# Per-head matmuls as pairs of array tiles, one bank for transposed x, and loops written out

## What was changed

The key product, the query product and the key-value sums take each head by itself: matmuls with 64 contraction rows (key, query) or 64 stationary columns (key-value sums), in pairs that take the two halves of the array; the key and query products write the two heads of a pair to different banks. phi_k and phi_q are thereby kept with even heads ahead of odd heads, and the scaled phi_q is put back in order when it is cut into high and low parts. Both halves of transposed x go through bank 0, one behind the other; ScalarE normalises a tile one step earlier, between the copies of the halves. The kept sums take 65 columns per head, in two banks. All loops over tiles are written out.

```diff
--- before.py
+++ after.py
...
@@ -142,7 +139,7 @@
         mreg = sb("mreg", [P, C * D])
         m_hi = mreg[:, 0:C * D // 2].bitcast(F16).rearrange("p (c n) -> p c n", c=C)
         m_lo = mreg[:, C * D // 2:].bitcast(F16).rearrange("p (c n) -> p c n", c=C)
-        XNW = C * (P + 1)
+        XNW = C * (P + 2)
         phi1 = [mreg[:, s * D:(s + 1) * D] for s in range(RING)]
         xn1 = [mreg[:, 3 * D + s * XNW:3 * D + (s + 1) * XNW].rearrange("p (c f) -> p c f", c=C)
                for s in range(RING)]
@@ -257,6 +254,12 @@
 
         def bank(b):
             return ps[:, b, :]
+
+        def kp(h):
+            return ps[:, 1 + 2 * h:3 + 2 * h, 0:HALF // 2]
+
+        def kvp(c):
+            return ps[:, 5 + c // CH, (c % CH) * (DH + 1):(c % CH + 1) * (DH + 1)]
 
 
         idx_loaded = sem("idx_loaded")
@@ -347,41 +350,18 @@
 
         def walk1(eng, step, edge):
 
-
-
-            for t in range(P1_FIRST):
+            for t in range(P1_BEFORE):
                 step(Tile(t))
-            with eng.Fori(0, P1_A) as i:
+            for e in range(ET):
                 for u in range(RING):
-                    step(Tile(P1_FIRST + u, i))
-            first = P1_FIRST + RING * P1_A
-
-            def period(e, tile):
-                for u in range(RING):
-                    edge(e, u)
-                    step(tile + u)
-                edge(e, RING)
-
-            def at(e):
-                period(Edges(e), Tile(first + RING * e))
-
-            at(0)
-            at(1)
-            with eng.Fori(1, ET // 2 - 1) as i:
-                for k in range(2):
-                    period(Edges(k, i), Tile(first + RING * k, i * 2))
-            at(ET - 2)
-            at(ET - 1)
-            for t in range(first + RING * ET, NT):
+                    edge(Edges(e), u)
+                    step(Tile(P1_BEFORE + RING * e + u))
+                edge(Edges(e), RING)
+            for t in range(P1_LAST, NT):
                 step(Tile(t))
 
         def walk2(eng, step):
-            for t in range(-2, P2_FIRST):
-                step(Tile(t))
-            with eng.Fori(0, P2_TURNS) as i:
-                for u in range(RING):
-                    step(Tile(P2_FIRST + u, i))
-            for t in range(P2_FIRST + RING * P2_TURNS, NT + 2):
+            for t in range(-2, NT + 2):
                 step(Tile(t))
 
 
...
@@ -655,30 +635,34 @@
                 act.wait_ge(rstd1_ready, count_of(t, 2, 2))
                 wait(act, kv_done, count_of(t - RING, 1, 1))
                 m = mv[t.slot]
-                act.activation(xn1[t.slot][:, :, 0:P], xin[t.slot][:, :].rearrange("p (c f) -> p c f", c=C),
+                act.activation(xn1[t.slot][:, :, 1:P + 1], xin[t.slot][:, :].rearrange("p (c f) -> p c f", c=C),
                                ACT.Identity, bias=m[:, 0:1], scale=m[:, 1:2]).then_inc(xn1_ready, 1)
 
-            def turn(t):
-
-                for h in range(2):
-                    act.wait_ge(x1_turned, count_of(t, 2, h + 1))
-                    wait(act, k_done, count_of(t - 1, 2, h + 1))
-                    act.activation(x1T[:, h * CH:(h + 1) * CH, :].rearrange("p c n -> p (c n)"), bank(h),
-                                   ACT.Copy).then_inc(x1T_ready, 1)
+            def turn(t, h):
+
+                act.wait_ge(x1_turned, count_of(t, 2, h + 1))
+                wait(act, k_done, count_of(t - 1, 2, h + 1))
+                act.activation(x1T[:, h * CH:(h + 1) * CH, :].rearrange("p c n -> p (c n)"), bank(0),
+                               ACT.Copy).then_inc(x1T_ready, 1)
 
             act.wait_ge(prep_dve, PREP_ALL)
             normal(Tile(0))
-            turn(Tile(0))
+            turn(Tile(0), 0)
+            normal(Tile(1))
+            turn(Tile(0), 1)
 
             def step(t):
-                if (t + 1).within(NT):
-                    normal(t + 1)
                 for h in range(2):
                     act.wait_ge(k_done, count_of(t, 2, h + 1))
                     wait(act, phik_ready, count_of(t - 1, 2, h + 1))
-                    negative_exp(ex1[:, h * HALF:(h + 1) * HALF], bank(2 + h), k_neg, kexp_done, count_of(t, 2, h + 1))
+                    negative_exp(ex1[:, h * HALF:(h + 1) * HALF].rearrange("p (i n) -> p i n", i=2), kp(h), k_neg,
+                                 kexp_done, count_of(t, 2, h + 1))
                 if (t + 1).within(NT):
-                    turn(t + 1)
+                    turn(t + 1, 0)
+                if (t + 2).within(NT):
+                    normal(t + 2)
+                if (t + 1).within(NT):
+                    turn(t + 1, 1)
                 if t.base < (P1_ZERO if t.i is None else P1_BEFORE):
                     act.dma_start(agg[bass.ds((t.n * ZSTEP + ZPREP) * P, ZSTEP * P), :]
                                   .rearrange("(p a) d -> p a d", p=P),
...
@@ -761,7 +746,9 @@
                 if n.within(NT):
                     act.wait_ge(a_ready, count_of(n, 1, 1))
                     wait(act, aT_loaded[t.slot], t.turn * 16 + 16)
-                    act.activation(as_[:, 0, :], phi[:, :], ACT.Copy, scale=s_a).then_inc(a_hi, 1)
+                    act.activation(as_[:, 0, :].rearrange("p (c i d) -> p i c d", i=2, d=DH),
+                                   phi[:, :].rearrange("p (i c d) -> p i c d", i=2, d=DH), ACT.Copy, scale=s_a)\
+                        .then_inc(a_hi, 1)
                 if p.within(NT):
                     act.wait_ge(gate_chain, count_of(p, GATE_N, GATE_EXP))
                     act.activation(exb[:, :], exb[:, :], ACT.Exp).then_inc(gate_exp, 1)
@@ -858,24 +845,30 @@
 
             pe.wait_ge(ohT_ready, len(GROUPS))
             pe.wait_ge(prep_dve, PREP_OHN)
-            for b in range(3):
-                pe.matmul(bank(4 + b), zeros[:, 0:P], zeros[:, 0:HALF], start=True, stop=False,
+            for b in range(2):
+                pe.matmul(bank(5 + b), zeros[:, 0:P], zeros[:, 0:HALF], start=True, stop=False,
                           skip_group_check=True)
 
             def turn(t):
                 pe.wait_ge(xn1_ready, count_of(t, 1, 1))
                 for h in range(2):
-                    wait(pe, x1T_ready, count_of(t - 1, 2, h + 1))
+                    wait(pe, x1T_ready, count_of(t, 2, h))
                     for c in range(CH):
-                        mm = pe.transpose(wide(h, P, c), xn1[t.slot][:, h * CH + c, 0:P], ident[:, :])
+                        mm = pe.transpose(wide(0, P, c), xn1[t.slot][:, h * CH + c, 1:P + 1], ident[:, :])
                     mm.then_inc(x1_turned, 1)
+
+            def head_of(t, c, i):
+                at = (c // CH * 2 + i) * CH + c % CH
+                return t[:, at * DH:(at + 1) * DH]
 
             def keyval(t, rows):
                 pe.wait_ge(phik_ready, count_of(t, 2, 2))
                 for c in range(C):
-                    mm = pe.matmul(bank(4 + c // 3)[:, (c % 3) * (P + 1):(c % 3 + 1) * (P + 1)],
-                                   phi1[t.slot][0:rows, c * P:(c + 1) * P], xn1[t.slot][0:rows, c, :],
-                                   start=False, stop=False, skip_group_check=True)
+                    for i in range(2):
+                        mm = pe.matmul(kvp(c)[i * DH:(i + 1) * DH, :],
+                                       head_of(phi1[t.slot], c, i)[0:rows, :],
+                                       xn1[t.slot][0:rows, c, i * (DH + 1):(i + 1) * (DH + 1)],
+                                       start=False, stop=False, skip_group_check=True)
                 mm.then_inc(kv_done, 1)
 
             pe.wait_ge(job_lo, len(JOBS))
@@ -889,8 +882,10 @@
                     pe.wait_ge(x1T_ready, count_of(t, 2, h + 1))
                     wait(pe, phik_ready, count_of(t - 1, 2, h + 1))
                     for c in range(CH):
-                        mm = pe.matmul(wide(2 + h, P, c), x1T[:, h * CH + c, :], wkbd[:, h * CH + c, :],
-                                       start=True, stop=True)
+                        for i in range(2):
+                            rows = slice(i * DH, (i + 1) * DH)
+                            mm = pe.matmul(kp(h)[:, i, c * DH:(c + 1) * DH], x1T[rows, h * CH + c, :],
+                                           wkbd[rows, h * CH + c, rows], start=True, stop=True)
                     mm.then_inc(k_done, 1)
                 if (t + 1).within(NT):
                     turn(t + 1)
@@ -975,13 +970,16 @@
                         pe.wait_ge(wq_split, 2)
                         pe.wait_ge(m_lo_done, 2 * C)
                     pe.wait_ge(xT_loaded, count_of(n, 16, 16))
-                    for h in range(2):
-                        wait(pe, elu_ready, count_of(t, 2, h + 1))
-                        for c in range(CH):
-                            cc = h * CH + c
-                            mm = thrice(wide(2 + h, P, c), xT[:, cc, :], xT[:, C + cc, :], wq_hi[:, cc, :],
-                                        wq_lo[:, cc, :], True, True)
-                        mm.then_inc(q_done, 1)
```

(54 more changed lines are left out.)

## The computation

```python
edge_index = jnp.stack([src, dst])            # 2500 edges
xn = _layernorm(x, axis=-1)
x = x + gnn(xn, edge_index, W, b) + mix(xn[None], Wq, Wk, Wv, Wo)[0]
x = x + ffn(_layernorm(x, axis=-1)[None], w_in, w_out, w1, w2, wg, we, gb, eb)[0]

# mix: 16 heads of 64 columns, Wq, Wk, Wv are (16, 64, 64), S = 10000
q, k, v = [jnp.einsum('bhsd,hde->bhse', x, W) for W in (Wq, Wk, Wv)]
phi_q, phi_k = jax.nn.elu(q) + 1.0, jax.nn.elu(k) + 1.0
kv = jnp.einsum('bhsd,bhse->bhde', phi_k, v)
k_sum = jnp.sum(phi_k, axis=2)
z = jnp.einsum('bhsd,bhd->bhs', phi_q, k_sum)
ctx = jnp.einsum('bhsd,bhde->bhse', phi_q, kv) / (z[..., None] + EPS)
return combined(ctx) @ Wo
```

## The kernel as it stood

| what | value |
| --- | --- |
| median of 3 runs | 2777.83 us |
| profiled execution, its time | 2776.52 us |
| profiled execution, its span | 2774.8 us |
| TensorE busy, matmul records | 2648.6 us (95%), 16454 |
| VectorE busy | 2272.6 us (82%) |
| ScalarE busy | 1273.3 us (46%) |
| GpSimd busy | 382.7 us (14%) |
| TensorE's share of the chain that ended last | 82% |
| instructions | 49611 |

### One profiled run, no edit

One profiled execution on the slowest core, in us unless ns is written; L12 is line 12 of the kernel. 1 busy time (PEld: TensorE's weight loads), 2 busy tenths in 40 slices (PEclk: granted clock), 3 DMA queues, 4 the chain that ended last, 5 costly groups with the idle time before them and its releaser, 6 DMA issues.

```text
span 2774.8 us, 49611 instructions
## 1 busy us (share of the span) xinstructions
PE 2648.6 (95%) x16454; PEld 1643.6 (59%) x16454; DVE 2272.6 (82%) x5164; ACT 1273.3 (46%) x1821; POOL 382.7 (14%) x595
## 2 busy tenths in 40 slices
PE   5899999869999999999999999999999999999997
PEld 4788888735555555555555555555555555555554
DVE  6678888768888888888888888888888888888884
ACT  1688888644344343434344343434343443434341
POOL 2134333101010101101010101101010101011010
PEclk9899999889999999999999999999999999999998
DMA  9985556445656555565656565555656555555641
GB/s 294 362 290 153 153 157 158 139 92 121 152 122 146 127 142 132 132 143 121 151 117 147 125 146 128 139 136 128 145 120 151 121 145 128 143 131 134 143 95 47
DMA packets 736557, 406.15 MB, mean 146 GB/s; under 512 B 678702, under 2 KB 678702, under 8 KB 736376
## 3 DMA queue, kind: packets, MB, share of 16 engines
q1 hardware_dynamic: 720072, 342.59, 51.0%
q10 hardware_dynamic: 10672, 41.94, 3.8%
q0 software_dynamic: 5760, 20.97, 3.3%
HBM read 146.38 MB, written 93.39 MB: 86 GB/s over the span
## 4 chain that ended last, share of the span: by engine, by line
PE 82%; DVE 8%; issue 3%; DMA 3%; ACT 2%; POOL 1%; DVEq 0%; ACTq 0%; SPq 0%; POOLq 0%
PE ps L955 19%; PE ps L957 19%; PE ps L958 19%; PE ps L964 5%; PE ps L965 5%; PE ps L966 5%; DMA agg_rows<-xn,e_idx 2%; PE ps L876 2%; DVE stats L1119 1%; PE ps L1007 1%; PE ps L892 1%; PE ps L991 1%; ACT mreg L649 1%; DVE mreg L1179 1%; PE ps L993 1%
## 5 line engine op out<-in xcount | busy, mean ns | idle before, releaser
L955 PE MATMUL ps<-w_hi,zreg 128*128 128x512 f16 x1264 | 480.7, 380 | 0.0
L957 PE MATMUL ps<-w_lo,zreg 128*128 128x512 f16 x1264 | 479.5, 379 | 0.0
L958 PE MATMUL ps<-w_hi,zreg 128*128 128x512 f16 x1264 | 479.3, 379 | 0.0
L957 PE MATMUL ps<-mreg,zreg 128*128 128x512 f16 x1264 | 479.1, 379 | 0.0
L958 PE MATMUL ps<-mreg,zreg 128*128 128x512 f16 x1264 | 479.1, 379 | 0.0
L955 PE MATMUL ps<-mreg,zreg 128*128 128x512 f16 x1264 | 479.0, 379 | 0.0
L760 ACT ACTIVATE greg<-greg,sc 128x1024 f16<-128x1024 f32 x79 | 90.7, 1148 | 429.6 <-DVE greg L1407 429.6
L602 POOL TENSOR_TENSOR phi<-phi,z 128x1024 f32<-128x1024 f32 x79 | 151.2, 1915 | 858.9 <-DVE z L1396 858.9
L731 ACT ACTIVATE xn<-zreg,mv 128x1024 f32<-128x1024 f32 x79 | 98.0, 1241 | 363.9 <-POOL mv L598 363.9
L767 ACT ACTIVATE exb<-exb 128x73 f32<-128x73 f32 x79 | 21.0, 265 | 467.4 <-DVE exb L1324 467.4
L955 PEld LDWEIGHTS ps<-w_hi,zreg 128*128 128x128 f16 x1264 | 123.8, 98 | 151.4 <-issue 20.9
(11 more groups left out here) (269 smaller groups left out, 5805.8 us busy)
## 6 DMA issues: line engine op xcount, KB each, us to landing
xreg<-in_x_dram SPq DMA_DIRECT2D x156, 512.0 KB, 3.6
greg<-agg_rows SPq DMA_DIRECT2D x78, 512.0 KB, 4.3
out_dram<-zreg SPq DMA_DIRECT2D x78, 512.0 KB, 3.3
agg_rows<-zreg ACTq DMA_DIRECT2D x10, 2048.0 KB, 14.7
agg_rows<-zreg ACTq DMA_DIRECT2D x16, 1024.0 KB, 5.0
zreg<-in_L_gnn_W_dram SPq DMA_DIRECT2D x1, 4096.0 KB, 15.1
agg_rows<-zreg ACTq DMA_DIRECT2D x1, 4096.0 KB, 13.6
zreg<-in_L_mix_Wo_dram SPq DMA_DIRECT2D x2, 1536.0 KB, 9.4
```

What stands on the lines that cost most here:

```text
L955: pe.matmul(bank(4 + h), lhs[:, c, :], u_hi[:, c, cols], start=(quarter == 0 and c == 0), stop=False)
L957: pe.matmul(bank(4 + h), lhs[:, c, :], u_lo[:, c, cols], start=False, stop=False)
L958: mm = pe.matmul(bank(4 + h), lhs[:, C + c, :], u_hi[:, c, cols], start=False, stop=(quarter == 3 and c == C - 1))
```

## A guess before measuring

The prediction took TensorE, closely followed by the ScalarE-VectorE chain, to bound the first pass and TensorE the second. It took 40 us off the first and 16 off the second: 2778 - 40 - 16 = 2722 us, range 2675 to 2790.

## Measured

Change in run time: +8.2%.

The changed kernel takes 3003.49 us (median of 4 runs, 3000.03 to 3014.09) against 2778.13 us before (4 runs, 2777.13 to 2779.56): ratio 1.0817, 95% interval 1.079 to 1.0845. The profiled execution took 3014.09 us, its span is 3012.4 us.

A forecast was written before the change was run, and what follows sets the result against it.

The forecast's parts named there:

- The step that failed: First pass: ScalarE's exponential, copy, normalise, copy at 4.7 us plus tenths for the shared bank, 5.1 us per tile.
- The gain in the first pass: First pass: TensorE no longer the limit, 0.5 us off per tile, times 79, 40 us.
- The key product in pairs: First pass, TensorE: 128 columns of weights still loaded per tile, so only part of a halving, 0.5 us off.
- The sums in pairs: First pass, TensorE: the key-value sums, 1.95 us per tile, halve, 1 us off.
- The query product in pairs: Second pass: perfect pairs save 0.7 us per tile; short instructions and layout changes leave 0.2 us net, 16 us.
- The written-out loops: Loops over tiles: take nothing off, since no gap stands there.
- The way to slower that was named: Second pass: query matmuls at 0.04 us or more, or layout drains, 55 us lost, 2813 us; chance of slower 0.17.

## Looking back

### Why the prediction was wrong

The prediction was 2722 us, range 2675 to 2790, with a chance of 0.78 that it is faster; the change takes 3003.5 us.

**The main cause: a ring of waits between ScalarE and TensorE in the first pass.** Both halves of transposed x go through one bank, so TensorE cannot do the second half before ScalarE has copied the first, which ScalarE does after the exponentials. The key-value sums stand behind those transposes in TensorE's order. ScalarE's normalising needs a slot that these sums must release, and the new order puts the second copy, and with it the second half of the key product, behind the normalising. A tile then takes 8.7 us on average where it took 5.4 before, edge work included, and the first pass ends at 802.1 us instead of 538.8: 263 us lost, against 26 gained behind it. It shows in both directions. With the single bank put into the kernel before and nothing else, it took 2921.7 us (144 more, and ScalarE's wait for the sums went from 49.0 to 115.0 us); with ScalarE's new order too, 2963.5 us (186 more), though neither has a paired matmul or a written-out loop. With ScalarE's order undone in the changed kernel it took 2868.7 us, and with the second bank and the full key product back as well 2745.4 us, 33 us below the kernel before. The new order was never run with two banks, so its cost by itself is open: behind the single bank it was 42 us with whole matmuls and 135 us in the changed kernel, where it also went with a lower clock.

**The step that failed** is the time of a tile in the first pass: ScalarE's order of operations was counted as 4.7 us, with a few tenths for the one bank, 5.1 us in all. Measured were 8.7 us. The step added up ScalarE's busy time and took its waits to be short. The wait for the sums of the tile three back stands in the code in front of the normalising. The kernel before normalised one tile ahead, and the sums it waited for were issued in front of the current key product; moved to two tiles ahead, it waits for sums that TensorE issues only behind the transposes that wait for ScalarE. The profile before showed that wait already, 49.0 us in the first pass; the change made it 236.0 us. ScalarE's own work hardly grew: it is busy for 1281.9 us in all, against 1273.3 before. An engine's sum of durations is the time of a tile only if it waits for no other engine in between.

**The gain in the first pass was too high as well.** The prediction took TensorE as the limit there and counted 40 us for the work taken off it. With the single bank, the new order and the key pairs undone, the paired sums still took 0.8 us per tile off TensorE, and the first pass ended only 8 us earlier. In the tiles ahead of the edge work a tile took 4.40 us in that run and 4.45 us before: from 110 to 160 us the kernel before had TensorE busy for 49.0 of 50 us, but ScalarE for 48.7 too. (TensorE's remaining 4.2 us per tile is a slip besides: 92.4% of 5.6 us less 1.5 us is 3.7; nothing hangs on it.)

**The clock made the loss larger.** The prediction let TensorE's time drop and did not ask what its clock would do. In the kernel before, with the single bank and the new order and so with whole matmuls in the ring, the granted clock was 1.00 (2.4 GHz) from 200 to 700 us. In the changed kernel, with the ring and pairs, it went back and forth between its two levels: 0.60 to 0.76 on average, and the 32 records of the sums took 2.00 us at 1.2 GHz where they take 1.15 at 2.4. Twelve added matmuls of zeros per tile in TensorE's gap raised the mean clock to 0.95 to 0.97 in the stretches from 200 to 600 us, and the kernel went from 3003.5 to 2898.9 us; its first pass ended at 686.8 us instead of 802.1. So at least 105 us of the loss are the clock's. Of the 263 us lost in the first pass these are 115; the other 148 remain with a nearly full clock, and are the ring's; with whole matmuls in it and a full clock it cost 186. The Trainium skill ("TensorE: Matmul & The Clock Gate", section "What's actually happening") says that the array's clock is gated between 1.2 and 2.4 GHz by how busy the array has been; the trace agrees in the two levels. What in the changed kernel let the clock fall is argued and not shown: the pairs leave less work in the ring, but the written-out loops differ too. The busy share of a profile does not settle it, since it grows when the clock falls: the changed kernel was busy for 80% of a stretch at a clock of 0.72, the one with whole matmuls for 69% at 1.00, but the same paired sums last 1.7 times as long at the lower level.

**The key product in pairs gained nothing.** The prediction counted 0.5 us per tile for it. At full clock its 32 records took 2.00 us against 1.95 for 16 before. Each still loads 128 columns of float32 weights, one load every 0.06 us, as fast as the matmuls come, and all its loads took 1.86 us, before as after; those of the sums, 64 columns each, went from 1.87 to 1.01 us. That the loads set the pace and those of the two halves do not overlap would explain both, but no run isolates it.

**The sums in pairs** were counted as halved, 1 us off; measured 1.95 to 1.15 us, 0.8 off. That was nearly right, but off the path, as said above.

**The query product in pairs** was counted at 0.7 us per tile saved and 0.5 lost again to short instructions and changes of the array's layout: 0.2 us net, 16 us in all. It was 0.31 us per tile, and 26 us from the end of the first pass to the end of the kernel. Its 48 matmuls start within 0.68 us where 24 started within 1.28 us. The worry that 48 short matmuls would be limited one by one did not come true: on average one starts every 0.014 us. The Trainium skill ("TensorEngine Tiling (Array Packing)", sections "Theoretical Speedup" and "Key Properties") gives up to 2 times for dimensions of 64 and says that a change of the tiling mode drains the array. The trace agrees with the first for float16: about half the time for the matmuls. It fits the second with a gap of about 0.1 us on each side of them (the last large matmul before them starts at 1502.77 and they start 0.31 us later, where large ones follow each other after 0.22), though it does not show that this is a drain. For the float32 key product it shows no speedup. So the direction was right, and what is lost again was set too high: it is the 0.2 us of the two gaps, not 0.5. The query product and its gaps together got 0.44 us shorter (from the large product ahead to the one behind, 1.56 to 1.12 us); where 0.13 us per tile of that went is not settled.

**The written-out loops** were counted at nothing, and that held: with them, and with two banks, the old order and the whole key product put back, the kernel took 33 us less than before, though instruction fetch on one queue rose from 0.43 to about 2.5 MB.

**The way to slower that was named**, costly query matmuls and drains for 2813 us, was the wrong one; the query product was the part that worked.

### What to carry to other kernels

When a change gives up a buffer or moves an operation earlier in one engine's order, write down for each wait which issue of the other engine releases it, and follow it round once; if it comes back to the same operation one tile on, the tile costs at least the sum of the ring, whatever the busy shares say. Bank space that packed matmuls need is a price: here the key pairs took the second transpose bank and gave no time for it. And where TensorE is made to wait with little work in between, look at its granted clock: here it fell, and TensorE's share of the ring grew with it.

### What the runs showed of the hardware

- Pairs of 64-row tiles in float16 ran side by side at 64 moving columns: 48 starts within 0.68 us against 24 within 1.28 us. In float32 with the same layout they brought nothing (2.00 against 1.95 us, with 1.86 us of weight loads in both), while pairs of 64-column tiles in float32 did (1.15 against 1.95 us, with 1.01 against 1.87 us of loads).
- A kernel got 105 us faster by added matmuls of zeros that nobody reads; the granted clock in its first pass was 0.91 to 0.97 with them and 0.60 to 0.76 without.
- TensorE kept its full clock in the ring with 128x128 matmuls, busy for 68 to 69% of a stretch. In the same ring with pairs of 64-wide ones and written-out loops it was busy for 79 to 86% and had a clock of 0.60 to 0.76. A busy share read at a low clock overstates the work: the same 32 records last 2.00 us at 1.2 GHz and 1.15 us at 2.4.
